# Feed-forward block: queries and keys projected once, the rotary partner rows exchanged by transfers within SBUF

**Profiler page.** How to read it: one execution, slowest core, us unless ns; L and a number is a source line. 1 busy time by engine, 2 the same in 40 slices (tenths; PEclk the granted TensorE clock), 3 DMA queues, 4 the chain that set the end, 5 groups by cost and what they waited for, 6 DMA issues and landing times. The chain is left out here.

```text
span 3374.0 us, 50847 instructions
## 1 busy us (share of the span) xinstructions
PE 3153.1 (93%) x18116; PEld 2675.1 (79%) x18116; DVE 2480.6 (74%) x3435; ACT 1718.4 (51%) x3267; POOL 1746.4 (52%) x1124
## 2 busy tenths in 40 slices
PE   5999999999999999999999997988989797899996
PEld 4888888888888888888888886867767565678996
DVE  4699999999999999999999996676675734522213
ACT  3466666666666666666666662253453306211000
POOL 4365665566656566556655654051351336246663
PEclk9999999999999999999999997989999899899998
DMA  5544544444454454445445443100000210123220
GB/s 195 155 122 107 126 106 112 122 123 111 106 127 121 108 122 110 113 122 122 109 108 129 106 110 114 43 28 28 1 16 1 70 50 1 59 73 122 85 88 32
DMA packets 216083, 312.50 MB, mean 93 GB/s; under 512 B 28576, under 2 KB 122016, under 8 KB 207648
## 3 DMA queue, kind: packets, MB, share of 16 engines
q1 hardware_dynamic: 213024, 300.84, 34.2%
q0 software_dynamic: 2816, 8.46, 0.7%
HBM read 151.85 MB, written 23.13 MB: 52 GB/s over the span
## 5 line engine op out<-in xcount | busy, mean ns | idle before, releaser
L480 POOL TENSOR_TENSOR es<-es,e 128x512 f32<-128x512 f32 x480 | 621.9, 1296 | 741.4 <-ACT e L556 741.4
L645 DVE TENSOR_TENSOR e_hl<-e,e_hl 128x512 fp32r<-128x512 f32 x512 | 679.7, 1328 | 0.3 <-ACT e L556 0.3
L489 POOL TENSOR_TENSOR c_lo<-raw,c_hi 128x512 fp32r<-128x512 f32 x248 | 426.9, 1721 | 0.0
L636 DVE TENSOR_SCALAR sc<-ps_s,top 128x512 f32<-128x512 f32 x512 | 384.6, 751 | 55.7 <-ACT e L556 1.4
L715 PEld LDWEIGHTS ps_s<-q_hl,k_hl 128*128 128x128 f32 x2048 | 308.5, 190 | 67.6 <-issue 28.4
L632 DVE TENSOR_TENSOR ps_s<-ps_s,right 128x512 f32<-128x512 f32 x512 | 353.4, 690 | 8.8 <-ACT right L565 7.7
L715 PE MATMUL ps_s<-q_hl,k_hl 128*128 128x256 f32 x2048 | 330.8, 284 | 15.4 <-DVE sc L636 15.4
L665 PE MATMUL ps_p<-c_hi,wa 128*128 128x512 f32 x1024 | 339.1, 392 | 4.5 <-PEq L115 4.5
L665 PE MATMUL ps_p<-wa,c_hi 128*128 128x512 f32 x1024 | 337.8, 391 | 0.0
L676 PE MATMUL ps_o<-e_hl,v_hl 128*128 128x256 f32 x2048 | 331.1, 284 | 3.3 <-DVE e_hl L645 3.3
L552 ACT ACTIVATE e_hl<-sc 128x512 fp32r<-128x512 f32 x512 | 324.6, 634 | 1.4 <-PE ps_o L676 1.0
(11 more groups left out here) (393 smaller groups left out, 7395.5 us busy)
## 6 DMA issues: line engine op xcount, KB each, us to landing
k_hl<-ot SPq DMA_DIRECT2D x1024, 128.0 KB, 2.8
raw<-in_ctx_t SPq DMA_DIRECT2D x64, 1024.0 KB, 6.3
raw<-in_L_ffn_W_experts SPq DMA_DIRECT2D x64, 256.0 KB, 2.9
q_hl<-q_hi_scratch SPq DMA_DIRECT2D x32, 256.0 KB, 5.5
q_hl<-q_lo_scratch SPq DMA_DIRECT2D x32, 256.0 KB, 6.4
raw<-in_L_xattn_Wkv SPq DMA_DIRECT2D x8, 512.0 KB, 4.8
q_hi_scratch<-qa_qh SPq DMA_DIRECT2D x16, 256.0 KB, 2.5
q_lo_scratch<-qa_ql SPq DMA_DIRECT2D x16, 256.0 KB, 3.5
```

Of the source, the lines that this page charges most:

```text
L480: g.tensor_tensor(ES[:, GL], ES[:, GL], e, ALU.add).then_inc(summed, 1)
L489: g.tensor_tensor(C_lo[:, n % 2, k, :], RAW[:, n % 2, k, :], C_hi[:, n % 2, k, :].bitcast(F32), ALU.subtract).then_inc(clo_done, 1)
L636: v.tensor_scalar(SC[:, s % 2].rearrange("p (j q) -> p j q", j=GRP), halves[:, :, 0, :], top[:, i * (M // P) + kt16:i * (M // P) + kt16 + ...
L645: v.tensor_tensor(E2[:, s % 2, :, 1, :], E[:, s % 2].rearrange("p (j q) -> p j q", j=GRP), E2[:, s % 2, :, 0, :].bitcast(F32), ALU.subtrac ...
```

**Starting point.**

| what | value |
|---|---|
| time, median of 3 runs | 3379.67 us (3374.82 to 3381.36) |
| time of the profiled execution | 3376.0 us |
| its span in the trace | 3374.0 us |
| granted TensorE clock, mean over the span | 0.974 |
| PE busy over the span | 3153.1 us (93%) |
| DVE busy | 2480.6 us (74%) |
| ACT busy | 1718.4 us (51%) |
| POOL busy | 1746.4 us (52%) |

**Reference program.**

```python
def _apply_rope(x, sin, cos):
    x1 = x[..., ::2]
    x2 = x[..., 1::2]
    r = jnp.stack([x1 * cos - x2 * sin, x1 * sin + x2 * cos], axis=-1)
    return r.reshape(x.shape)
...
q = (src @ Wq).reshape(Bb, Tt, H, DH).transpose(0, 2, 1, 3)
k = (src @ Wk_c @ Wk).reshape(Bb, Tt, H, DH).transpose(0, 2, 1, 3)
v = (src @ Wv_c @ Wv).reshape(Bb, Tt, H, DH).transpose(0, 2, 1, 3)
q = _apply_rope(q, sin, cos)
k = _apply_rope(k, sin, cos)
attn = jnp.einsum('bhqd,bhkd->bhqk', q, k) / np.sqrt(DH)
attn = softmax(attn)
sa = (attn @ v) @ Wo
x = _rmsnorm(src + sa, norm1_w)
...
```

**Change tried.** The second product of each unit is gone, and with it the swapped weights. ScalarE copies the one PSUM bank of a unit to `PLAIN` in SBUF; SyncE sends two transfers per unit, even partitions of `PLAIN` to odd partitions of `SWAPPED` and the other way round (64 partitions x 2 KB each). VectorE multiplies the bank with the cosine into `R`, and two units later `SWAPPED` in place with the sine; GpSimd adds. Banks, `R`, `PLAIN` and `SWAPPED` have four buffers each (`NB`). `SWAPPED` lies in the memory of `V`, `PLAIN` in that of the scores.

```diff
-        WQ_hi, WQ_lo, WS_hi, WS_lo = W4
-        WK = sb("wk", [P, 2, D])
+        WQ_hi, WQ_lo = W4[0:2]
+        NB = 4
+        WK = sb("wk", [P, D])
...
-        R = flat(PT[:]).rearrange("p (r s f) -> p r s f", r=2, s=2)
+        R = flat(PT[:]).rearrange("p (n f) -> p n f", n=NB)
+        S0 = sb("s", [P, H, P])
+        PLAIN = flat(S0[:]).rearrange("p (n f) -> p n f", n=NB)
+        SWAPPED = V[:, 0:NB]
...
         def _(sp):
...
             sp.dma_start(RAW[:], rows(wo)).then_inc(wo_in, 16)
+            for u in range(NU):
+                sp.wait_ge(plain_copied, u + 1)
+                if u >= NB:
+                    sp.wait_ge(roped, u - NB + 1)
+                for n in range(2):
+                    sp.dma_start(SWAPPED[n::2, u % NB, :], PLAIN[1 - n::2, u % NB, :]).then_inc(swap_in[u % NB], 16)
...
         def _(g):
-            g.wait_ge(wkv_in, 32)
-            for n in range(2):
-                g.tensor_copy(WK[:, 1, n::2], WK[:, 0, 1 - n::2]).then_inc(k_swapped, 1)
             for u, (w, c, t) in enumerate(UNITS):
-                g.wait_ge(multiplied, 2 * (u + 1))
+                g.wait_ge(turned_by_cos, u + 1)
+                g.wait_ge(turned_by_sin, u + 1)
                 dst = (QT if w == "q" else KT_)[:, c, t * HALF:(t + 1) * HALF]
-                g.tensor_tensor(dst, R[:, u % 2, 0], R[:, u % 2, 1], ALU.add).then_inc(roped, 1)
+                g.tensor_tensor(dst, R[:, u % NB], SWAPPED[:, u % NB], ALU.add).then_inc(roped, 1)
...
         def _(a):
...
+            for u in range(NU):
+                a.wait_ge(one_done, u + 1)
+                if u >= NB:
+                    a.wait_ge(swap_in[u % NB], 32 * (u // NB))
+                a.copy(PLAIN[:, u % NB], bank(4 + u % NB)).then_inc(plain_copied, 1)
             a.wait_ge(wo_in, 16)
-            a.wait_ge(two_done, NU)
...
         def _(v):
...
-            v.wait_ge(wq_lo_done, 1)
-            for dst, src in ((WS_hi, WQ_hi), (WS_lo, WQ_lo)):
-                for n in range(2):
-                    v.tensor_copy(dst[:, :, n::2], src[:, :, 1 - n::2]).then_inc(swapped, 1)
...
-            for u in range(NU):
-                v.wait_ge(two_done, u + 1)
+            for u in range(NU + 2):
+                if u < NU:
+                    v.wait_ge(plain_copied, u + 1)
+                    if u >= NB:
+                        v.wait_ge(roped, u - NB + 1)
+                    by_table(R[:, u % NB], bank(4 + u % NB), 0).then_inc(turned_by_cos, 1)
                 if u >= 2:
-                    v.wait_ge(roped, u - 1)
-                for s in range(2):
-                    v.tensor_tensor(R[:, u % 2, s]..., bank(4 + 2 * (u % 2) + s)..., ROPE_T[:, s:s + 1]..., ALU.mult).then_inc(multiplied, 1)
+                    n = u - 2
+                    v.wait_ge(swap_in[n % NB], 32 * (n // NB + 1))
+                    by_table(SWAPPED[:, n % NB], SWAPPED[:, n % NB], 1).then_inc(turned_by_sin, 1)
...
         def _(t_):
...
-                if u >= 2:
-                    t_.wait_ge(multiplied, 2 * (u - 1))
+                if u >= NB:
+                    t_.wait_ge(turned_by_cos, u - NB + 1)
+                    t_.wait_ge(plain_copied, u - NB + 1)
                 f_ = slice(c * P, (c + 1) * P)
-                for s in range(2):
-                    out = bank(4 + 2 * (u % 2) + s)
-                    if w == "q":
-                        hi, lo = ((WQ_hi, WQ_lo), (WS_hi, WS_lo))[s]
-                        mm = exact(out, [((hi[:, k, f_], lo[:, k, f_]), ...) for k in range(KC)])
-                    else:
-                        mm = t_.matmul(out, WK[:, s, f_], CT[:, 0, half(t)], start=True, stop=True)
-                mm.then_inc(two_done, 1)
+                out = bank(4 + u % NB)
+                if w == "q":
+                    mm = exact(out, [((WQ_hi[:, k, f_], WQ_lo[:, k, f_]), ...) for k in range(KC)])
+                else:
+                    mm = t_.matmul(out, WK[:, f_], CT[:, 0, half(t)], start=True, stop=True)
+                mm.then_inc(one_done, 1)
             t_.wait_ge(roped, NU)
```

More of the change, by code:

```diff
@@ L1494, in stage_ffn_attend @@
         PT = sb("pt", [P, H, P])
-        R = flat(PT[:]).rearrange("p (r s f) -> p r s f", r=2, s=2)
-        S = (sb("s", [P, H, P])[:], RAW[:].rearrange("p k (h f) -> p (k h) f", f=P), CT[:].rearrange("p a (h f) -> p (a h) f", f=P))
+        R = flat(PT[:]).rearrange("p (n f) -> p n f", n=NB)
+        S0 = sb("s", [P, H, P])
+        PLAIN = flat(S0[:]).rearrange("p (n f) -> p n f", n=NB)
+        SWAPPED = V[:, 0:NB]
+        S = (S0[:], RAW[:].rearrange("p k (h f) -> p (k h) f", f=P), CT[:].rearrange("p a (h f) -> p (a h) f", f=P))
         mx = sb("mx", [P, 2, H])
@@ L1510, in stage_ffn_attend @@
         bank = lambda n, w=512: ps[:, n * 512:n * 512 + w]
-        names = """const_in wkv_in wo_in wq_hi_done wq_lo_done swapped k_swapped vchain
-            c_done ct_copied two_done multiplied roped v_done v_copied
+        names = """const_in wkv_in wo_in wq_hi_done wq_lo_done plain_copied turned_by_cos turned_by_sin vchain
+            c_done ct_copied one_done roped v_done v_copied
             s_done maxed s_expd p_turned pt_copied pv_done scaled ot_hi ot_lo y_done y_read xf_done f_turned xt_hi xt_lo
@@ L1515, in stage_ffn_attend @@
         sems = {n: ctx.enter_context(nc.semaphore("g_" + n)) for n in names}
-        (const_in, wkv_in, wo_in, wq_hi_done, wq_lo_done, swapped, k_swapped, vchain,
-         c_done, ct_copied, two_done, multiplied, roped, v_done, v_copied,
+        (const_in, wkv_in, wo_in, wq_hi_done, wq_lo_done, plain_copied, turned_by_cos, turned_by_sin, vchain,
+         c_done, ct_copied, one_done, roped, v_done, v_copied,
          s_done, maxed, s_expd, p_turned, pt_copied, pv_done, scaled, ot_hi, ot_lo, y_done, y_read, xf_done, f_turned, xt_hi,
          xt_lo, logits_done, lt_copied, logits_turned, logits_read, wg_hi_done, wg_lo_done, halved, summed, rec_done, prefetched) = (sems[n] for n in names)
+        swap_in = [ctx.enter_context(nc.semaphore(f"g_swap_in{n}")) for n in range(NB)]
         block = ctx.enter_context(nc.Block())
@@ L1532, in _ @@
             rows = lambda w: w.rearrange("(k p) n -> p k n", p=P)
-            sp.dma_start(WK[:, 0], wk).then_inc(wkv_in, 16)
+            sp.dma_start(WK[:], wk).then_inc(wkv_in, 16)
             sp.dma_start(WV[:], wv).then_inc(wkv_in, 16)
@@ L1629, in _ @@
             v.tensor_tensor(flat(WG_lo[:]), flat(WG[:]), flat(WG_hi[:]).bitcast(F32), ALU.subtract).then_inc(wg_lo_done, 1)
-            for u in range(NU):
-                v.wait_ge(two_done, u + 1)
-                if u >= 2:
-                    v.wait_ge(roped, u - 1)
-                for s in range(2):
-                    v.tensor_tensor(R[:, u % 2, s].rearrange("p (b f) -> p b f", f=P),
-                                    bank(4 + 2 * (u % 2) + s).rearrange("p (b f) -> p b f", f=P),
-                                    ROPE_T[:, s:s + 1].broadcast_to([P, HALF // P, P]), ALU.mult).then_inc(multiplied, 1)
+            by_table = lambda out, x, s: v.tensor_tensor(out.rearrange("p (b f) -> p b f", f=P), x.rearrange("p (b f) -> p b f", f=P),
+                                                         ROPE_T[:, s:s + 1].broadcast_to([P, HALF // P, P]), ALU.mult)
+            for u in range(NU + 2):
[4 more added lines that the diff above has]
+                    by_table(R[:, u % NB], bank(4 + u % NB), 0).then_inc(turned_by_cos, 1)
+                if u >= 2:
+                    n = u - 2
+                    v.wait_ge(swap_in[n % NB], 32 * (n // NB + 1))
+                    by_table(SWAPPED[:, n % NB], SWAPPED[:, n % NB], 1).then_inc(turned_by_sin, 1)
             for k in STEPS:
@@ L1697, in _ @@
                 if u == 0:
-                    t_.wait_ge(swapped, 4)
+                    t_.wait_ge(wq_lo_done, 1)
                 if w == "k" and c == 0 and t == 0:
-                    t_.wait_ge(k_swapped, 2)
+                    t_.wait_ge(wkv_in, 32)
                     t_.wait_ge(ct_copied, 4)
-                if u >= 2:
-                    t_.wait_ge(multiplied, 2 * (u - 1))
+                if u >= NB:
+                    t_.wait_ge(turned_by_cos, u - NB + 1)
+                    t_.wait_ge(plain_copied, u - NB + 1)
                 f_ = slice(c * P, (c + 1) * P)
-                for s in range(2):
-                    out = bank(4 + 2 * (u % 2) + s)
-                    if w == "q":
-                        hi, lo = ((WQ_hi, WQ_lo), (WS_hi, WS_lo))[s]
-                        mm = exact(out, [((hi[:, k, f_], lo[:, k, f_]), (XT_hi[:, k, half(t)], XT_lo[:, k, half(t)])) for k in range(KC)])
-                    else:
-                        mm = t_.matmul(out, WK[:, s, f_], CT[:, 0, half(t)], start=True, stop=True)
-                mm.then_inc(two_done, 1)
+                out = bank(4 + u % NB)
+                if w == "q":
+                    mm = exact(out, [((WQ_hi[:, k, f_], WQ_lo[:, k, f_]), (XT_hi[:, k, half(t)], XT_lo[:, k, half(t)])) for k in range(KC)])
```

(6 more changed lines are left out.)

**Forecast.** TensorE was taken to set the pace where the change acts; 22 us saved in the query units, less 2.5 in the key units and 0.5 for the clock, gives 19, so 3379.7 - 19 = 3361 us, range 3354 to 3369.

**After the run.** Run time stayed within half a per cent, down by 0.43%.

| | before | after |
|---|---|---|
| median of 7 runs | 3379.67 us | 3363.40 us |
| lowest to highest | 3374.82 to 3384.53 | 3359.87 to 3371.23 |
| span of the profiled execution | 3374.0 us | 3361.2 us |

The medians differ by 16.3 us. The ratio over all the runs is 0.9957 (95% interval 0.9945 to 0.9968), which is 14.5 us (10.8 to 18.6): faster, by 0.3 to 0.6%.

A forecast was written before the change was run, and what follows sets the result against it.

The forecast's parts named there:

- 22 us for this term: Query units: half of TensorE's matmuls goes, so 44.50 us become about 22.3, saving 22 us.
- the additions by GpSimd release the scores: End of the key units: the scores wait for GpSimd's last addition, so all of this lies on the path.
- over four buffers 1.45 us a unit: Key units: a buffer is held 5.8 us from transfer issue to addition, so four buffers allow 1.45 us a unit.
- raised to 1.7: Key units: VectorE, SyncE and the buffers hang on each other in order, so 1.7 us a unit was taken.
- the sine product's price: Key units: VectorE's sine product was taken to last 0.69 us.
- the forecast's transfer, sine product, addition and signals: End of the key units: transfer 3.4 us, sine 0.7, addition 1.3 and signals, before the scores.
- its way to a slower kernel: Transfers: landings of 16 us would give 4.5 us a unit and a time near 3394 us; chance of slower 0.04.
- scores at a lower clock: After the key units: TensorE, idle at their end, may start the scores at a lower clock, costing 0.5 us.

**Why the prediction was right, and where one term was too small.**

Forecast: 3361 us, range 3354 to 3369. Measured: 3363.4 us, against 3379.67 before.

**The main cause.** The kernel is faster because the query units issue 12 matmuls instead of 24 on an engine that was never idle there. A query unit took 5.44 us before and takes 2.72 after. With each query product issued twice in the changed kernel, and all else kept, the time was 3382.7 us, 0.17% above the kernel before (interval 0.07% to 0.26%), and the stretch from the stage's first transfer issue to the scores was 21.7 us longer. That kernel too has the deeper buffers and no swapped weight copies, so neither of these made the gain. The prediction said 22 us for this term; from the stage's first transfer issue to the first key matmul the traces show 22.2, of which 21.8 lie in the query units. That the additions by GpSimd release the scores, so that all of it counts, held too.

**The term that was mis-sized.** The prediction let the key units grow from 16.5 to about 19 us, "over four buffers 1.45 us a unit", raised to 1.7, and priced the sine product at 0.69 us. They grew to 22.45 us, so 5.8 us were given back and not 2.5. The interval between units was 1.96 us. The failed step is the sine product's price: it was taken from a product that reads PSUM, while the new one reads its data and its table from SBUF. Beside a GpSimd addition it is recorded with 1.43 us and ends 0.55 us after the addition does, so the 1.27 us of the addition and 0.69 us up to the next one follow each other instead of overlapping. With the sine product reading PSUM and all transfers kept, it took 0.68 us, the interval was 1.56 us, and the scores started 18.5 us after the first key matmul. With the transfers taken out and the operand left in SBUF it stayed at 1.43 us and 22.44 us. The traces show this, and the whole times do not: these two kernels took 3362.5 and 3364.3 us, within the spread of the runs.

The Trainium skill, "SBUF — State Buffer", section "Who interferes with whom", states that the two get in each other's way: "A DVE instruction with two SBUF inputs contends with a GpSimd instruction that reads SBUF". This trace agrees, 1.43 us against 0.68 for one shape, and a product from PSUM is untouched beside the same additions.

Of the 3.4 us missed, 1.8 lie in the interval (seven times 1.96 in place of 1.7). The rest, 1.6, lies at both ends: the first key unit's cosine product started 2.0 us after the first key matmul (1.5 was forecast), and from the last cosine product at 2757.45 to the scores at 2764.15 it took 6.7 us, where the forecast's transfer, sine product, addition and signals come to some 5.6. There too sine products and additions hold each other up: the longest addition took 1.70 us. VectorE's last three sine products and GpSimd's last three additions fill this end:

```profile
2758.05 3.71 DVE L1637 TENSOR_TENSOR g_v<-g_v,g_rope 128x512 f32<-128x512 f32 x3
2759.63 4.47 POOL L1564 TENSOR_TENSOR g_kt<-g_pt,g_v 128x512 f32<-128x512 f32 x3 [0.69 <-DVE g_v L1637]
```

VectorE waited for no transfer in it, so that 5.6 comes near 6.7 is partly luck: the forecast filled this end with a transfer of 3.4 us and one product.

**The transfers.** The prediction took 2.8 us to land, from transfers of the same size elsewhere, and had landings of 16 us as its way to a slower kernel (at 4.5 us a unit, where its own terms add up to 19.0 us over four buffers, 4.7). They landed in 2.0 us, 2.6 at most, and without them not even 0.1 us was gained on the way to the scores. A four-buffer loop through the transfers was counted at 1.45 us a unit and would have fitted under the 1.96 that bound, so the loop wasn't what set the pace. At the shorter interval of 1.56 us, with the sine product reading PSUM, the last sine product did wait 0.7 us for its transfer.

**The clock.** 0.5 us was set aside for scores at a lower clock, a size that no row gave. The granted clock did fall in the key units, from 1.00 to 0.81 of full speed, as TensorE was busy 7.84 of 22.45 us there. The first scores took 2.09 us before and after: in both kernels they ran at half speed, the level of 1.2 GHz (granted clock 0.51 and 0.50). A loss came later, in the first eight transposes of the attention weights, before first:

```profile
2797.47 1.07 PE L1717 MATMUL g_ps<-g_ident,g_s 128*128 128x128 f32 x8 [3.61 <-ACT g_v L1603]
2783.26 1.94 PE L1727 MATMUL g_ps<-g_ident,g_s 128*128 128x128 f32 x8 [5.31 <-ACT g_v L1614]
```

They ran at a granted clock of 1.00 before, after 3.61 us of idle time, and of 0.50 after the change, behind 5.31 us. From the first to the third scores it is 20.10 us before and 20.97 after, so this term came out at 0.9 us, at another place than forecast. That the idle time in the key units brought it about is not shown: the kernel with only the queries changed kept a granted clock of 1.00 there, and its eight transposes took 1.94 us as well.

**The sum.** 22.2 gained less 5.8 given back is 16.4 us up to the first scores, where the forecast had 19.5; less the 0.9 behind them it is 15.5, where it had 19. The medians differ by 16.3 us, 2.7 less than the forecast 19 and well inside a range of 15. The whole times can't confirm the sum to a microsecond: the interval of their ratio reaches from 10.8 to 18.6 us.

**What the part for the keys was worth.** Halving the number of float32 products of 0.86 us (8 key products instead of 16) bought nothing, since what follows it became the limit. With the key units as before and only the queries changed, the kernel took 3356.6 us, and the way from the first key matmul to the scores 17.30 us in place of 22.45. The whole times of these two kernels were 3356.6 and 3363.4 us in different sets of runs and their ratio intervals overlap; the 5 us are the traces'.

**What to carry to other kernels.**

Work taken from a busy engine pays in full only as long as the next engine in the chain keeps up: count the new interval of each stretch, here 2.72 us a query unit (TensorE) but 1.96 a key unit (VectorE and GpSimd in turns) where TensorE needed 1.72 before. When an operand moves from PSUM to SBUF, take the duration of a VectorE product from a row with both operands in SBUF and GpSimd at work beside it, and if GpSimd reads SBUF in the same loop, add their times rather than take the larger. Swapping partitions with transfers within SBUF was cheap here, with the products that read them placed two units later: 32 of them, 128 KB each, cost no time that could be measured on the path at 1.96 us a unit.

**What the runs showed of the hardware.**

A VectorE product of 128x512 float32, both operands in SBUF, was recorded with 1.43 us beside a GpSimd addition of 1.27 us that had started 0.4 us before it, and 0.68 us with GpSimd idle. It wasn't slowed in proportion: its end came 0.55 us after the addition's. In the kernel with only the queries changed, two such products that started 0.3 us before an addition's end took 0.85 and 0.84 us, and ended 0.55 us after it as well. It worked the other way round as well: additions that normally take 1.27 us took up to 1.70 when a sine product was under way as they started. The same product with its data in PSUM took 0.68 us in both cases.

Transfers of 64 partitions x 2 KB from even to odd partitions within SBUF took 0.57 us to issue and 2.0 us to land, with 1.9 the fastest and 2.6 the slowest of 32.
